# Normed rows kept in the dead places of `below`, nine places for `hi`, and a row's last steps spread over more units

## The diff under test

`rows` (two buffers of 128 x 1024) is gone: row c of a layer's result now lives in chunk c of `below`, whose side sum has been read by then. The 8 KB per partition go to two more places of `hi`. `mean2`, `var`, `rstd` and `shift` get two copies each. The steps of a row stand at other distances, per kind (1, 2, 3 is the phase).

```diff
-HI_RING = 7
+HI_RING = 9
...
-        rows = sb("rows", [P, 2, UNITS, P])
...
-        early = rows[:, 1, :, :].rearrange("p t f -> p (t f)")
+        early = below[:, 0:CHUNK]
...
+        def rows_of(c):
+            return by_row(below, c)
...
-        COPY, TURN, TAKE = 7, 5, 12
+        COPY = {1: 6, 2: 6, 3: 6}
+        TURN = {1: 5, 2: 8, 3: 6}
+        TAKE = {1: 12, 2: 14, 3: 13}
+        ADD_HI, ADD_LO = TAKE[3] + 3, TAKE[3] + 6
+        STATS = {2: (TAKE[2] + 1, TAKE[2] + 2), 3: (ADD_LO + 3, ADD_LO + 6)}
+        MOMENTS = {kind: last + 1 for kind, (_, last) in STATS.items()}
+        SHIFT = {kind: at + 11 for kind, at in MOMENTS.items()}
+        NORM = {kind: at + 9 for kind, at in SHIFT.items()}
+        ROUND, LOWER = NORM[2] + 3, NORM[2] + 4
+        STORE = NORM[3] + 14
...
                 pool.wait_ge(var_ready, e + 1)
-                if e:
-                    pool.wait_ge(normed, e)
-                pool.tensor_tensor(rstd[:, :], var[:, :], minus_half[:, :], ALU.pow).then_inc(rstd_ready, 1)
+                if e >= 2:
+                    pool.wait_ge(normed, e - 1)
+                pool.tensor_tensor(rstd[:, e % 2, :], var[:, e % 2, :], minus_half[:, :], ALU.pow).then_inc(rstd_ready, 1)
...
             def add_x(I):
                 dve.wait_ge(turned, turn_no(2, I) + 1)
-                if I >= 2:
-                    dve.wait_ge(x1_ready, I - 1)
-                dve.tensor_tensor(rows[:, I % 2, :, :], by_tile(main_of(2, I)), by_row(feats, I),
+                dve.tensor_tensor(rows_of(I), by_tile(main_of(2, I)), by_row(feats, I),
                                   ALU.add).then_inc(summed, 1)
...
                 dve.wait_ge(stats_ready, e + 1)
-                if e:
-                    dve.wait_ge(norm_ready, e)
+                if e >= 2:
+                    dve.wait_ge(norm_ready, e - 1)
```

More of the change, by code:

```diff
@@ L137, in build @@
         stats = sb("stats", [P, UNITS, 6])
-        mean2 = sb("mean2", [P, UNITS])
+        mean2 = sb("mean2", [P, 2, UNITS])
         gap = sb("gap", [P, UNITS])
-        var = sb("var", [P, UNITS])
-        rstd = sb("rstd", [P, UNITS])
+        var = sb("var", [P, 2, UNITS])
+        rstd = sb("rstd", [P, 2, UNITS])
         minus_half = sb("minus_half", [P, UNITS])
-        shift = sb("shift", [P, UNITS])
-        early = rows[:, 1, :, :].rearrange("p t f -> p (t f)")
+        shift = sb("shift", [P, 2, UNITS])
+        early = below[:, 0:CHUNK]
         d_sb = early[:, 0:NR * T].rearrange("p (r t) -> p r t", t=T)
@@ L213, in build @@
         deg_step = sem("deg_step")
-        stored = [sem(f"stored{k}") for k in range(2)]
-        COPY, TURN, TAKE = 7, 5, 12
+        stored = sem("stored")
+        COPY = {1: 6, 2: 6, 3: 6}
[8 more added lines that the diff above has]
+        STORE = NORM[3] + 14
         DEG = ends[1, NC - 1] + 2 * UNITS
@@ L240, in _ @@
                         load_x(J + 1, u // 5)
-                    c = due(3, n, 5 * UNITS)
+                    c = due(3, n, STORE)
                     if c is not None:
                         sp.wait_ge(normed, norm_no(3, c) + 1)
-                        sp.dma_start(out_chunks[c], rows[:, c % 2, :, :]).then_inc(stored[c % 2], 16)
+                        sp.dma_start(out_chunks[c], rows_of(c)).then_inc(stored, 16)
             sp.wait_ge(normed, 2 * NC)
-            sp.dma_start(out_chunks[NC - 1], rows[:, (NC - 1) % 2, :, :]).then_inc(stored[(NC - 1) % 2], 16)
-            for k in range(2):
-                sp.wait_ge(stored[k], 16 * (NC // 2))
+            sp.dma_start(out_chunks[NC - 1], rows_of(NC - 1)).then_inc(stored, 16)
+            sp.wait_ge(stored, 16 * NC)
         @block.gpsimd
@@ L300, in norm_rows @@
                 for t in tiles:
-                    done = act.activation(rows[:, e % 2, t, :], rows[:, e % 2, t, :], ACT.Identity,
-                                          bias=shift[:, t:t + 1], scale=rstd[:, t:t + 1])
+                    done = act.activation(rows_of(e % NC)[:, t, :], rows_of(e % NC)[:, t, :], ACT.Identity,
+                                          bias=shift[:, e % 2, t:t + 1], scale=rstd[:, e % 2, t:t + 1])
                 return done
@@ L306, in round_x1 @@
                 act.wait_ge(normed, norm_no(2, I) + 1)
-                act.activation(by_row(x1_hi, I), rows[:, I % 2, :, :], ACT.Copy).then_inc(x1_hi_ready, 1)
+                act.activation(by_row(x1_hi, I), rows_of(I), ACT.Copy).then_inc(x1_hi_ready, 1)
             for b, (phase, I, J, dual) in enumerate(blocks):
@@ L323, in _ @@
                     for kind in (1, 2, 3):
-                        r = due(kind, n, COPY)
+                        r = due(kind, n, COPY[kind])
                         if r is not None and not (kind == 2 and r > 0):
                             copy_out(kind, r)
-                    r = due(1, n, COPY + 1)
+                    r = due(1, n, COPY[1] + 1)
                     if r:
                         keep_side(r)
-                    for kind, after in ((2, TAKE + 11), (3, TAKE + 13)):
+                    for kind, after in NORM.items():
                         r = due(kind, n, after)
@@ L336, in _ @@
                             norm_rows(norm_no(kind, r), range(HALF, UNITS)).then_inc(normed, 1)
-                    r = due(2, n, TAKE + 14)
+                    r = due(2, n, ROUND)
                     if r is not None:
@@ L370, in take_msg @@
                 dve.wait_ge(turned, turn_no(3, c) + 1)
[L371 to L375, removed]
+                dve.tensor_tensor(rows_of(c), by_tile(main_of(3, c)), per_row(inv_deg, c),
                                   ALU.mult).then_inc(msg_step, 1)
@@ L379, in add_x1_hi @@
                 dve.wait_ge(msg_step, 2 * c + 1)
-                dve.tensor_tensor(rows[:, c % 2, :, :], rows[:, c % 2, :, :], by_row(x1_hi, c).bitcast(F32),
+                dve.tensor_tensor(rows_of(c), rows_of(c), by_row(x1_hi, c).bitcast(F32),
                                   ALU.add).then_inc(msg_step, 1)
@@ L384, in add_x1_lo @@
                 dve.wait_ge(msg_step, 2 * c + 2)
-                dve.tensor_tensor(rows[:, c % 2, :, :], rows[:, c % 2, :, :], by_row(x1_lo, c).bitcast(F32),
+                dve.tensor_tensor(rows_of(c), rows_of(c), by_row(x1_lo, c).bitcast(F32),
                                   ALU.add).then_inc(summed, 1)
@@ L390, in statistics @@
                 for t in tiles:
-                    done = dve.bn_stats(stats[:, t, :], rows[:, e % 2, t, :])
+                    done = dve.bn_stats(stats[:, t, :], rows_of(e % NC)[:, t, :])
                 return done
@@ L395, in moments @@
                 dve.wait_ge(stats_ready, e + 1)
-                if e:
-                    dve.wait_ge(norm_ready, e)
+                if e >= 2:
+                    dve.wait_ge(norm_ready, e - 1)
                 dve.tensor_tensor(gap[:, :], stats[:, :, 1], stats[:, :, 4], ALU.subtract)
-                dve.tensor_tensor(mean2[:, :], stats[:, :, 1], stats[:, :, 4], ALU.add)
-                dve.tensor_tensor(var[:, :], stats[:, :, 2], stats[:, :, 5], ALU.add).then_inc(moments_ready, 1)
+                dve.tensor_tensor(mean2[:, e % 2, :], stats[:, :, 1], stats[:, :, 4], ALU.add)
+                dve.tensor_tensor(var[:, e % 2, :], stats[:, :, 2], stats[:, :, 5], ALU.add).then_inc(moments_ready, 1)
             def spread(e):
@@ L405, in spread @@
                                          op0=ALU.mult, op1=ALU.mult)
-                dve.tensor_scalar(var[:, :], var[:, :], 1.0 / P, EPS, ALU.mult, ALU.add).then_inc(spread_ready, 1)
+                dve.tensor_scalar(var[:, e % 2, :], var[:, e % 2, :], 1.0 / P, EPS, ALU.mult, ALU.add).then_inc(spread_ready, 1)
             def variance(e):
                 dve.wait_ge(spread_ready, e + 1)
-                dve.tensor_tensor(var[:, :], var[:, :], gap[:, :], ALU.add).then_inc(var_ready, 1)
+                dve.tensor_tensor(var[:, e % 2, :], var[:, e % 2, :], gap[:, :], ALU.add).then_inc(var_ready, 1)
             def shifts(e):
                 dve.wait_ge(rstd_ready, e + 1)
-                dve.scalar_tensor_tensor(out=shift[:, :], in0=mean2[:, :], scalar=-0.5, in1=rstd[:, :],
+                dve.scalar_tensor_tensor(out=shift[:, e % 2, :], in0=mean2[:, e % 2, :], scalar=-0.5, in1=rstd[:, e % 2, :],
                                          op0=ALU.mult, op1=ALU.mult).then_inc(norm_ready, 1)
@@ L418, in lower_x1 @@
                 dve.wait_ge(x1_hi_ready, I + 1)
-                dve.tensor_tensor(by_row(x1_lo, I), rows[:, I % 2, :, :], by_row(x1_hi, I).bitcast(F32),
+                dve.tensor_tensor(by_row(x1_lo, I), rows_of(I), by_row(x1_hi, I).bitcast(F32),
                                   ALU.subtract).then_inc(x1_ready, 1)
@@ L462, in _ @@
                                       slot(hi, n, HI_RING).bitcast(F32), ALU.subtract).then_inc(lo_ready, 1)
-                    r = due(2, n, COPY)
+                    r = due(2, n, COPY[2])
                     if r:
                         add_below(r)
```

(30 more changed lines are left out.)

## The program it belongs to

```python
def adj_layer_0(x, A, weight, d_list, filt, bias):
    xw = x @ weight
    y = sum(d_list * filt * d_list, axis=0)[:, None] * (A @ xw)
    return layernorm(x + A @ y + bias)            # over the 128 features

def adj_layer_1(x1, A):
    msg = A.T @ x1
    inv_deg = 1 / A.sum(axis=0)                   # 0 where that is inf
    return layernorm(x1 + msg * inv_deg[:, None])
```

## Where the time went without the edit

| | before |
|---|---|
| time, median of 3 | 2174.22 us (2174.09 to 2174.43) |
| profiled execution, its own time | 2175.08 us |
| its span | 2173.3 us |
| mean granted TensorE clock | 0.996 |
| TensorE busy | 2131.8 us (98%) |
| VectorE busy | 1766.8 us (81%) |
| ScalarE busy | 1574.5 us (72%) |
| DMA queue of the matrix, share of 16 engines | 89.1% |

### One profiled run, no edit

The page is one execution under the profiler, slowest core; times in us unless marked ns, Lnnn a source line. Parts: engine busy times, 40 slices in busy tenths (PEclk is TensorE's granted clock), DMA queues, the critical chain, the costliest instruction groups (busy, mean ns, idle before and its releaser), DMA issues.

```text
span 2173.3 us, 26168 instructions
## 1 busy us (share of the span) xinstructions
PE 2131.8 (98%) x9472; PEld 1757.3 (81%) x9472; DVE 1766.8 (81%) x1833; ACT 1574.5 (72%) x2199; POOL 59.5 (3%) x23
## 2 busy tenths in 40 slices
PE   7999999999999999999999999989999999999997
PEld 6788888888888888888888787868888888888885
DVE  7989696777675756667669999999899999998996
ACT  7878595766564645656568888878788788787884
POOL 0000000000000000000000101020000000000000
PEclk9999999999999999999999999999999999999998
DMA  9999797887776766888879999989999999999994
GB/s 370 397 341 366 245 360 254 272 297 237 262 263 202 249 208 194 267 271 281 310 233 373 353 386 367 362 296 376 384 394 385 384 398 378 396 386 384 398 378 194
DMA packets 206401, 698.27 MB, mean 321 GB/s; under 512 B 21568, under 2 KB 38336, under 8 KB 206272
## 3 DMA queue, kind: packets, MB, share of 16 engines
q1 hardware_dynamic: 205696, 696.34, 89.1%
q10 hardware_dynamic: 576, 0.26, 0.0%
HBM read 692.32 MB, written 4.19 MB: 320 GB/s over the span
## 4 chain that ended last, share of the span: by engine, by line
PE 83%; DVE 8%; issue 4%; DMA 3%; POOL 2%; ACT 1%; SPq 0%; ACTq 0%; POOLq 0%
PE acc L553 82%; DVE raw_r L461 5%; DMA raw<-AT 3%; POOL rstd L262 2%; PE acc L523 1%; DVE stats L391 1%; PE acc L532 0%; DVE rows L366 0%; DVE w_lo L348 0%; DVE y_r L419 0%; DVE turn L360 0%; DMA bias_sb<-bias 0%; ACT rows L301 0%; ACT hi L322 0%; ACT hi L319 0%
## 5 line engine op out<-in xcount | busy, mean ns | idle before, releaser
L461 DVE TENSOR_TENSOR raw_r<-raw,hi 128x1024 fp32r<-128x1024 f32 x1312 | 1547.2, 1219 | 123.3 <-ACT hi L322 52.3
L322 ACT ACTIVATE hi<-raw 128x1024 fp32r<-128x1024 f32 x800 | 834.4, 1058 | 229.5 <-PE acc L553 223.2
L553 PE MATMUL acc<-hi,w_hi 128*128 128x512 f32 x2048 | 598.0, 391 | 11.5 <-DVE w_lo L348 10.5
L553 PE MATMUL acc<-raw_r,w_hi 128*128 128x512 f32 x2048 | 597.8, 391 | 3.7 <-DVE raw_r L461 3.2
L553 PE MATMUL acc<-hi,w_lo 128*128 128x512 f32 x2048 | 595.6, 390 | 0.0
L319 ACT ACTIVATE hi<-raw 128x1024 fp32r<-128x1024 f32 x512 | 536.0, 1050 | 27.0 <-DMA raw<-AT 15.4
L553 PEld LDWEIGHTS acc<-hi,w_hi 128*128 128x128 f32 x2048 | 383.5, 188 | 92.9 <-issue 11.3
L553 PEld LDWEIGHTS acc<-raw_r,w_hi 128*128 128x128 f32 x2048 | 383.1, 188 | 91.2 <-DVE raw_r L461 12.4
L553 PEld LDWEIGHTS acc<-hi,w_lo 128*128 128x128 f32 x2048 | 385.3, 188 | 80.7
L553 PE MATMUL acc<-hi,feats_r 128*128 128x512 f32 x1024 | 316.1, 390 | 0.0
L553 PE MATMUL acc<-raw_r,feats_r 128*128 128x512 f32 x1024 | 315.4, 389 | 0.5 <-DVE raw_r L461 0.5
(11 more groups left out here) (43 smaller groups left out, 216.1 us busy)
## 6 DMA issues: line engine op xcount, KB each, us to landing
raw<-AT SPq DMA_DIRECT2D x800, 512.0 KB, 5.0
raw<-A SPq DMA_DIRECT2D x512, 512.0 KB, 5.4
feats<-x SPq DMA_DIRECT2D x16, 256.0 KB, 12.0
out<-rows SPq DMA_DIRECT2D x8, 512.0 KB, 6.5
rows<-d ACTq DMA_DIRECT2D x1, 96.0 KB, 3.5
rows<-filt ACTq DMA_DIRECT2D x1, 96.0 KB, 5.2
w_sb<-weight ACTq DMA_DIRECT2D x1, 64.0 KB, 2.6
bias_sb<-bias ACTq DMA_DIRECT2D x1, 0.5 KB, 6.1
```

The costliest lines, as they stand in the source:

```text
L322: act.activation(slot(hi, n, HI_RING), slot(raw, n, RAW_RING), ACT.Copy).then_inc(hi_ready, 1)
L461: dve.tensor_tensor(slot(lo, n, RAW_RING), slot(raw, n, RAW_RING), slot(hi, n, HI_RING).bitcast(F32), ALU.subtract).then_inc(lo_ready, 1)
L553: done = pe.matmul(acc[into][:, h, :], w, tile[:, h * BANK:(h + 1) * BANK], start=start, stop=False, skip_group_check=True)
```

## A guess before measuring

The prediction took TensorE, idle for only 41.5 us, to bound the kernel. It summed 8.0 + 3.7 + 2 + 1 - 2.5 = 12 us of gain, so 2162 us, with 2158.5 to 2168 us as the range.

## Measured

The kernel now needs 0.72% less time.

| | before | after |
|---|---|---|
| time, median | 2174.15 us (2173.36 to 2174.97, 6 runs) | 2158.49 us (2157.95 to 2159.41, 6 runs) |
| ratio, 95% interval | | 0.9928 (0.9918 to 0.9938) |
| span of the profiled execution | 2173.3 us | 2156.6 us |
| TensorE busy / idle | 2131.8 / 41.5 us | 2126.6 / 30.0 us |

The change makes the kernel 15.7 us faster (2174.15 - 2158.49). The forecast was 12 us; the time lies 0.01 us under the lower end of the range (2158.5 us).

A forecast was written before the change was run, and what follows sets the result against it.

The forecast's parts named there:

- the gain lies between 1190 and 1490 us, but for 1 us in phase 1: Gain expected where phase 2's rows end, plus about 1 us of wait at the end of row 0 in phase 1.
- the tail stays: At the kernel's end, as at its start, no change in time was expected.
- the 8.0 us of waits for the sum: Phase 2 row ends: TensorE's 8.0 us waiting for the sum with `below` ahead of a transpose would go.
- the longer lead: Phase 2: sum one unit earlier, transpose three later, giving some 4 us more to cover waits of at most 3.8 us.
- VectorE's stall for the power: Phase 2: VectorE's 12.3 us standing still for GpSimd's power in eight rows would go, shift being nine units behind the variance.
- VectorE is nearly as loaded as TensorE: Between 1190 and 1490 us: VectorE busy 299.2 against TensorE's 303.1 in 315 us, so not all waits may go.
- its lead and the steps moved out of the stretch: Rows 4 to 7: two more places lengthen VectorE's lead, and last steps move into phase 3; no separate size given.
- The slow clock: Behind the longest gap in phase 2: granted clock 0.87 over 15 us, about 2 us lost at lower speed.
- The size of the waits: TensorE between 1190 and 1490 us: 8.0 us waiting for the sum and 3.7 us for `lo`.
- The waits that I left for the end: Waits for `lo` expected to remain: 2 to 3 us, entered in the sum as 2.5 us.
- The forecast's way to a slower kernel: VectorE stands still at the sum until the row ends, losing its lead; eight rows cost 1.5 us more each: 2186 us.

## Review

### Why the prediction was right in direction and short in size

The main cause, worth 8 of the 15.7 us, is the place of one small instruction. VectorE computes a row's variance, GpSimd raises it to -1/2, and VectorE needs the result for shift, the term that the layer's normalization adds to each row. Shift stood two units behind the variance, and VectorE stood still 1.5 us for it in each row of phase 2 (12.3 us in eight). Between 1390 and 1490 us rows 4 to 7 end; there VectorE has hardly any time to spare, and its lateness reached TensorE as waits, with TensorE's clock at half behind some of them. With shift nine units behind the variance the kernel took 2159.79 us instead of 2167.76 us, all else equal (8.0 us), and with shift alone put back into the changed kernel the time rose from 2158.49 to 2166.31 us (7.8 us). The stall is seen in the kernel before so (start us, us, engine, instruction, and in brackets the idle time ahead of it and its releaser):

```profile
1432.67 0.15 DVE L410 TENSOR_TENSOR var<-var,gap 128x8 f32<-128x8 f32 x1
...
1432.75 2.35 DVE L461 TENSOR_TENSOR raw_r<-raw,hi 128x1024 fp32r<-128x1024 f32 x2
...
1432.91 3.69 POOL L262 TENSOR_TENSOR rstd<-var,minus_half 128x8 f32<-128x8 f32 x1 [10.24 <-DVE var L410]
...
1436.63 0.17 DVE L414 SCALAR_TENSOR_TENSOR shift<-mean,rstd 128x8 f32<-128x8 f32 x1 [1.53 <-POOL rstd L262]
```

and what it did to TensorE a few us later so (TensorE's matmuls, same columns):

```profile
1437.43 0.61 PE L553 MATMUL acc<-hi,w_lo 128*128 128x512 f32 x2
...
1439.12 0.73 PE L553 MATMUL acc<-raw_r,w_hi 128*128 128x512 f32 x2 [1.08 <-DVE raw_r L461]
...
1443.66 1.97 PE L532 MATMUL acc<-ident,turn 128*128 128x128 f32 x8 [3.81 <-DVE turn L360]
```

Step by step:

- That the gain lies between 1190 and 1490 us, but for 1 us in phase 1, and the tail stays: right, but phase 1 gave 1.8 us. The tail takes 18.0 us in both.
- That the 8.0 us of waits for the sum went because sum and transpose were moved apart in the orders: **this step failed.** Those waits did go, but with sum and transpose put back to where they had stood (7 and 5 units behind the row's end) the changed kernel took 2159.58 us, only 1.1 us more. The wait's label named the instruction that TensorE came to first, not what had made VectorE late. Where the transpose stood late and the shift early, the same stalls came out as 6.8 us of waits for `lo`, VectorE's remainder of each unit, and none for the sum, and the kernel took 2166.31 us. The prediction also put the longer lead at some 4 us; it is four units of some 1.36 us, 5.4 us.
- That VectorE's stall for the power goes: right, but in the prediction it stood as a side effect without a price, and it was the largest item: the later shift brought 8.0 us with the old places of sum and transpose and 7.8 us with the new ones.
- That VectorE is nearly as loaded as TensorE, and that its lead and the steps moved out of the stretch count: right in kind. The layout with two more places for the rounded units was worth 4.4 us (2174.15 to 2169.79 us) with every step at its old distance; seven places instead of nine cost 1.7 us with the new ones. A row's last steps (norm, rounding, x1_lo) later were worth some 2 us, with ranges that overlap. Whether the 4.4 us come from the places alone, or in part from rows no longer sharing two buffers, no run separates.
- The slow clock: forecast 2 us, measured 2.2 us, and that is luck. The forecast took a granted clock of 0.87 over the 15 us from 1430 us as work at lower speed. But the clock fell inside the gap, while TensorE stood still, and stayed low beyond the end of that window (stretch; its length; busy us and instructions of PE, PEld, DVE, ACT, POOL; granted clock; DMA):

```profile
1441.00:1443.00 2.00, 0.00 (x0) 0.00 (x0) 2.00 (x3) 2.00 (x3) 0.00 (x0) 0.55 0.75 272
1443.00:1445.00 2.00, 1.34 (x7) 1.34 (x8) 2.00 (x3) 1.76 (x2) 0.00 (x0) 0.50 0.04 16
1445.00:1447.00 2.00, 2.00 (x7) 1.71 (x7) 2.00 (x3) 0.00 (x0) 0.00 (x0) 0.50 0.00 0
```

  TensorE worked only 1.34 us of that window's slow part; what this overcounts and what lies behind 1445 us happen to cancel. Behind the 3.81 us wait eight transposes and six matmuls took 4.33 us from start to start (1443.66 to 1447.99), where 0.80 and 1.36 us are usual.
- **The size of the waits was the term most mis-sized.** They were taken at the 11.7 us of the column of idle time. A wait costs more than that: the pair of matmuls at 1437.43 us is normally followed after 0.45 us, and was after 1.69 us, so 1.24 us were lost where the row says 1.08, since the row counts the pair as busy for 0.61 us. Summed so from start to start, the ten waits had cost 13.6 us.
- The waits that I left for the end were too many: 2.5 us against 1.4 us, by the same reading of starts 1.9 us.

The forecast's own sum was 11.7 + 2 + 1 - 2.5 = 12.2 us. With the sizes as measured it is 13.6 + 2.2 + 1.8 - 1.9 = 15.7 us. These sizes come from the two profiled executions, which lie 16.7 us apart, so 1 us has no item; that the sum equals the distance of the medians is chance.

The forecast's way to a slower kernel, that VectorE would wait for the end of a row at its sum and lose its lead, has no trace: in the changed kernel no wait of VectorE for TensorE shows between 1185 and 1490 us, and ScalarE waited once, 0.3 us, to copy out a row.

### What to carry to other kernels

A wait's label names the last thing that came, not the reason why its engine was late: follow that engine back to where it last stood still, and price that first. In an in-order stream, a result from another engine should be asked for as late as its buffers allow, and the buffers (here four small tiles in two copies, and a dead tensor for the rows) are what allows it; here it helped only in phase 2, as the next section shows; with the shift later, the sum with `below`, the transpose, taking the row and its statistics could stand where they had stood, at 1.3 us more, 0.7 of it in phase 1. When waits are priced, take the distance from start to start of the instructions on both sides, not the idle column alone.

### What the hardware showed that I had not expected

**GpSimd's power does not end while VectorE subtracts without a break.** With VectorE idle, at the end of the kernel before, it took 1.64 us; in each of the other 15 rows before, 3.69 to 4.29 us. In the changed kernel it took up to 11.64 us:

```profile
1733.38 11.64 POOL L273 TENSOR_TENSOR rstd<-var,minus_half 128x8 f32<-128x8 f32 x1 [80.38 <-DVE var L415]
...
1742.30 1.22 DVE L466 TENSOR_TENSOR raw_r<-raw,hi 128x1024 fp32r<-128x1024 f32 x1
...
1745.05 0.17 DVE L419 SCALAR_TENSOR_TENSOR shift<-mean,rstd 128x8 f32<-128x8 f32 x1 [1.53 <-POOL rstd L273]
```

Here VectorE ran its subtractions of two tensors in SBUF without a break for nine units, and then stood still 1.53 us all the same, just as it had with shift two units behind the variance. Where something else came between, the power ended about 1.5 us later:

```profile
1412.55 4.83 POOL L273 TENSOR_TENSOR rstd<-var,minus_half 128x8 f32<-128x8 f32 x1 [65.59 <-DVE var L415]
...
1415.80 1.22 DVE L375 TENSOR_TENSOR below<-acc,feats 128x1024 f32<-128x1024 f32 x1
...
1416.93 1.22 DVE L466 TENSOR_TENSOR raw_r<-raw,hi 128x1024 fp32r<-128x1024 f32 x1
```

The operation with one input in PSUM (`acc`) starts at 1415.80 us, and the power ends at 1417.38 us (1412.55 + 4.83). So the later shift does not seem to help by the time that passes, but because in phase 2 one of VectorE's other operations comes by in that time. One kernel shows both: with sum and transpose in their old places and the shift nine units behind the variance, VectorE stood still at none of the eight shifts of phase 2 and at each of the next seven in phase 3, where the power took 11.63 or 11.64 us. Not every operation in between does it: with sum and transpose put back in the changed kernel, a shift of 0.18 us at 1425.46 us went by, and the power begun at 1424.51 us ended at 1430.54 us, 1.6 us after the sum with `acc` began. Most of the power's lengths in the changed kernel, 2.57, 3.69, 4.83, 5.96, 7.09 us and on, lie 1.12 to 1.14 us apart, one subtraction each. This reading is argued from the traces; no run changed only the operation in between.

The Trainium skill, page "SBUF — State Buffer", section "SBUF: two separate sides", says that VectorE and GpSimd share a pair of SBUF ports as "an exclusive lock, not a bandwidth split", and that a VectorE operation with two SBUF inputs takes it against a GpSimd operation that reads SBUF. The trace agrees on GpSimd's side (1.64 us grew to 11.64 us). By the same sentence VectorE would be blocked for as long as GpSimd's operation holds the pair; that is not seen: the subtraction at 1416.93 us began while the power ran and took its usual 1.22 us.

**A wait of 2.1 us may or may not bring the slow clock.** The kernel before waited 2.09 us ahead of the transposes at 1415.6 us; the kernel with the old distances and norm, rounding and x1_lo 12 units later, the shift early, waited 2.09 us, too, at 1410.7 us. The granted clock just behind it, before:

```profile
1415.60:1418.00 2.40, 2.38 (x15) 2.12 (x16) 2.40 (x7) 0.00 (x0) 0.00 (x0) 1.00 0.77 311
```

and in the other kernel:

```profile
1411.00:1414.00 3.00, 3.00 (x12) 2.71 (x11) 3.00 (x7) 0.00 (x0) 0.58 (x1) 0.50 0.52 212
```

0.50 is the lower of the two levels, 1.2 of 2.4 GHz. There the same wait cost 1.7 us more, by starts (the transposes 0.8 us over their 0.80, the four matmuls behind them 0.9 us over their 0.90). Whether such a wait is followed by the low clock could not be read off its length.
